# Aggregation of a graph layer: three sets of one-hot and sum bank, the next one-hot made ahead, one sum per thousand edges

## The chip, the cores and the metric

The kernel runs on one core of one Trainium2 chip. The metric is the device time of one execution in microseconds, the median of several runs. TensorE (PE) multiplies matrices, VectorE (DVE), ScalarE (ACT) and GpSimd (POOL) compute on vectors, SyncE (SP) issues DMAs. Each engine runs its own list of instructions and waits on semaphores for the others.

## The reference

One layer over 12,500 nodes of 256 features with 200,000 edges, sorted by their target `dst`. The part that matters here is the graph attention:

```python
e = leaky_relu(proj_s[src] + proj_t[dst]) @ W_attn.T         # a score per edge
alpha = softmax of e over the edges of one src
agg = segment_sum(feature[src] * alpha[:, None], dst)        # a row of 256 per node
x = x + agg @ W_fc.T + b_fc + linear_attention(x)
x = x + mixture_of_experts(layernorm(x))
```

## The kernel before

The program runs in steps, one behind the other with a barrier between: `project`, `edges` (an index step, then `score`), `extent`, `reshift`, `aggregate`, `mix`, `experts`. Two of them are changed.

`score` goes over 400 chunks of 500 edges: GpSimd gathers a row of 512 numbers for each edge, TensorE adds the target's projection by a one-hot product, ScalarE and VectorE make the score. ScalarE also makes the one-hots of the chunk two ahead (`hot_of_first`, and `hots_of_more` where the chunk's targets reach into further blocks of 128 nodes), and in `attend` does its share of the linear attention (a copy at n = 0, exponentials at n = 3 of every eight chunks).

`aggregate` does `segment_sum` over 200 windows of 1000 edges (125 partitions x `JA` = 8 columns). The nodes lie in 98 blocks of 128 in the tile `acc`. Since the edges are sorted, a window touches one block or a few; `T.plan_a` holds the first and the last block of each window, and how many further blocks came before it. The work of window w:

- SyncE loads its rows (1000 KB, one of four buffers `rows`) and low bits of `src` (250 KB). Before it reuses a buffer it waits for TensorE's sums of window w - 4 (`hot_used`).
- TensorE's `picking` (24 small products, three windows ahead) and VectorE's `weigh` (8 scans, two windows ahead) look up the log-sum of each edge's source; `exponent` writes `e_s`.
- ScalarE takes the exponential (`att`), scales the 8 columns of rows by it, and makes `low_hot` for window w + 3.
- VectorE's `relate` (L1386) subtracts the block's first row from `dst`. Then for each half k of the window: `add(k, ...)` (L1375) adds the bank `part[k]` of the block before to `acc`, and `one_hot(k)` (L1379) compares 512 elements. Half of `weigh` stands behind each.
- TensorE's `pair` (L1490) multiplies the 4 one-hots of half 0 with the rows into `part[0]`, waits, and the 4 of half 1 into `part[1]`. Each product of this type shows as two matrix instructions. For each further block of the window the whole pair is done again, in a loop.

So there are two one-hot tiles and two banks; a one-hot is made right before TensorE needs it, and `add` of a bank comes one pair late, behind the next pair's `relate`. VectorE's list is unrolled over 8 windows (`turn`, one loop turn), with a first and a last turn written apart, and at the loop's top reads the plan twice (L533).

Of the kernel before, what the change touches and what calls it, by code (L numbers as in the profile page):

```python
# [27 lines left out]
P = 128  # L28
# [516 lines left out]
def planned(eng, T, w):  # L545

    first, last, more = unpacked(eng, T, T.plan_a, w)
    if isinstance(w, int) and w == 0:
        return first, last, 0
    return first, last, T.nc.s_assert_within(more + w, 1, MOST, skip_runtime_bounds_check_because="the second pair is number 1 or later")  # L550

# [61 lines left out]
def score(nc, T):  # L613
# [5 lines left out]
    with ExitStack() as ctx:  # L619
# [158 lines left out]
        def _(act):  # L778
# [74 lines left out]
            def body(c, b, i, regs, ahead, t, n):  # L853
                if not isinstance(c, int) or c + 2 < NC:
                    hot_of_first(c + 2, (b + 2) % 4, i + (b + 2) // 4, regs)
                ahead()
                relu(c, b)
                if from_(c, 1):
                    exps(c - 1, b - 1)
                if not isinstance(c, int) or c + 4 < NC:  # L860
                    indices(c + 4, b)
                if not isinstance(c, int) or c + 2 < NC:
                    hots_of_more(c + 2, (b + 2) % 4, regs)
                attend(t, n)

# [371 lines left out]
def aggregate(nc, T):  # L1237

    NW = T.src.shape[0] // CA
    with ExitStack() as ctx:  # L1240
# [32 lines left out]
        low_ready, picked, blk_ready, log_ready = sem("low_ready"), sem("picked"), sem("blk_ready"), sem("log_ready")  # L1273
        e_ready, att_ready, rows_ready, rel_ready = sem("e_ready"), sem("att_ready"), sem("rows_ready"), sem("rel_ready")
        hot_ready, hot_used, cleared, added = sem("hot_ready"), sem("hot_used"), sem("cleared"), sem("added")
        pad_ready, acc_in, agg_out = sem("pad_ready"), sem("acc_in"), sem("agg_out")
# [5 lines left out]
        @block.sync  # L1282
        def _(sp):

            def lows(w, b):
                if from_(w, 4):
                    sp.wait_ge(low_ready, w - 3)
                    sp.sem_inc(T.passed, 1)
                sp.dma_start(low_b[:, b], T.low_flat[bass.ds(w * CA, CA)].partition_broadcast(P)).then_inc(low_in[b], 16)

            def load(w, b, i):
                if not isinstance(w, int) or w + 2 < NW:
                    lows(w + 2, (b + 2) % 4)
# [12 lines left out]

            end = sp.value_load(T.plan_a[0:1, NW:NW + 1], min_val=0, max_val=MOST)
            sp.wait_ge(added, ((end >> SHIFT) + NW) * 2 + 2)
# [15 lines left out]
        def _(dve):  # L1324
            dve.wait_ge(iota_ready, 1)
            dve.memset(acc[:, full, :], 0.0).then_inc(pad_ready, 1)
            dve.memset(part[0][:, 0:D], 0.0)
            dve.memset(part[1][:, 0:D], 0.0).then_inc(cleared, 1)
            dve.tensor_scalar(minus_lane[:], lane[:], -1.0, None, ALU.mult).then_inc(lane_ready, 1)
# [8 lines left out]
            dve.tensor_copy(look_b[:, 2], look_f[:]).then_inc(look_ready, 1)  # L1338
            dve.wait_ge(cleared, 1)

# [25 lines left out]

            def add(k, n, blk):

                if not isinstance(n, int) or n > 0:
                    dve.wait_ge(hot_used, n * 2 + (k - 1))  # L1370
                    dve.wait_ge(added, n * 2 + k)
                elif k:
                    dve.wait_ge(added, k)
                row = acc[:, bass.ds(blk, 1), :].rearrange("p a d -> p (a d)")
                dve.tensor_tensor(row, row, part[k][:, 0:D], ALU.add).then_inc(added, 1)  # L1375

            def one_hot(k):

                dve.tensor_tensor(hot[k][:], iota[:].unsqueeze(1).broadcast_to([R, J, P]),  # L1379
                                  rel[:, k * J:(k + 1) * J].unsqueeze(2).broadcast_to([R, J, P]), ALU.is_equal).then_inc(hot_ready, 1)  # L1380

            def relate(w, n, blk):

                if not isinstance(n, int) or n > 0:
                    dve.wait_ge(hot_ready, n * 2)
                dve.tensor_scalar(rel[:], dst_t[:, bass.ds(w * JA, JA)], first_row[:, bass.ds(blk, 1)], None, ALU.subtract).then_inc(rel_ready, 1)  # L1386

            def chunk(w, b, prev, span):
                first, last, n = span
                relate(w, n, first)  # L1390
                for k in range(2):
                    add(k, n, prev)
                    if k == 0:
                        dve.wait_ge(rel_ready, n + 1)
                    one_hot(k)
                    if not isinstance(w, int) or w + 2 < NW:
                        weigh(w + 2, b + 2, k)
                        if k:
                            exponent(w + 2, b + 2)
                with dve.If(first < last):  # L1400
                    with dve.Fori(1, last - first + 1) as d:
                        blk = nc.s_assert_within(first + d, 1, T.NB - 1, skip_runtime_bounds_check_because="it is at most last")
                        relate(w, n + d, blk)
                        for k in range(2):
                            add(k, n + d, blk - 1)
                            if k == 0:
                                dve.wait_ge(rel_ready, n + d + 1)
                            one_hot(k)

            def turn(w0):  # L1410
                prev = 0 if isinstance(w0, int) and w0 == 0 else planned(dve, T, w0 - 1)[1]
                span = planned(dve, T, w0)
                for t in range(8):
                    chunk(w0 + t, t % 4, prev, span)
                    prev = span[1]
                    if t < 7:
                        span = planned(dve, T, w0 + t + 1)

            dve.wait_ge(dst_in, 16)
            for w in range(2):  # L1420
                weigh(w, w, 0)
                weigh(w, w, 1)
                exponent(w, w)
            dve.wait_ge(acc_in, 32)
# [4 lines left out]
            prev = planned(dve, T, NW - 1)[1]  # L1429
            end = dve.value_load(T.plan_a[0:1, NW:NW + 1], min_val=0, max_val=MOST)  # L1430
            for k in range(2):
                add(k, (end >> SHIFT) + NW, prev)

# [36 lines left out]
        def _(pe):  # L1470
            pe.wait_ge(cleared, 1)
            pe.wait_ge(look_ready, 5)
# [12 lines left out]

            def pair(b, n):
                for k in range(2):
                    pe.wait_ge(hot_ready, n * 2 + (k + 1))
                    for t in range(J):
                        mm = pe.matmul(part[k][:, 0:D], hot[k][:, t], rows[:, b, k * J + t], start=t == 0, stop=t == J - 1)  # L1490
                    mm.then_inc(hot_used, 1)

            def chunk(w, b, i, span, ahead):
                first, last, n = span
# [690 lines left out]
```

## Time and profile before

| | |
|---|---|
| median of 3 runs | 6189.92 us (6187.65 to 6190.9) |
| profiled execution, time | 6191.58 us |
| profiled execution, span | 6189.5 us |
| busy over the span: PE, DVE, ACT, POOL | 83%, 63%, 43%, 43% |
| TensorE's clock, mean granted | 0.915 of full speed |
| `score` and what lies around it | about 260 to 3120 us |
| `aggregate` | about 3193 to 4860 us |
| `mix` and `experts` | 4860 us to the end |

The span runs from the first to the last instruction of the profiled execution. A busy share over the whole span mixes steps with different limits, so the steps are read apart. An idle time is written behind the instruction that ended it, with who released it; "issue" means that nothing the profile shows was waited for.

### The profile page before, as it was taken

The numbers are of one execution on the slowest core, as the hardware profiler recorded it, in microseconds if no ns is written. First come the engines' busy times: TensorE is split into PE (matmuls) and PEld (weight loads), VectorE is DVE, ScalarE is ACT, GpSimd is POOL, SyncE is SP. The second block draws the span as 40 slices with busy tenths as digits, with TensorE's granted clock in tenths as the row PEclk, the third lists the DMA queues.
The fourth block names the chain that finished last, engine by engine and source line by source line (L and its number), as shares of the span: only waits on it lengthen the run. The fifth ranks groups of instructions, "written<-read, shape, count | busy, mean of one in ns | idle before, by whom it ended". The sixth has DMA issues, their size and how long they took to land. (4 is left out here: it accounts for less than half of the span.)

```text
span 6189.5 us, 119151 instructions
## 1 busy us (share of the span) xinstructions
PE 5156.4 (83%) x26902; PEld 4165.8 (67%) x26903; DVE 3884.6 (63%) x15383; ACT 2679.5 (43%) x5162; POOL 2662.3 (43%) x2192
## 2 busy tenths in 40 slices
PE   8994888888899999999947787889989544499996
PEld 5553777777778877888836676677777444366664
DVE  4553888778777887787746566666767466333332
ACT  2221444444444544455547676666666211122221
POOL 0001788888778888878700000000000177444443
PEclk9997999999999999999979999999999655699998
DMA  4446999999999999999977766666666433344445
GB/s 130 126 122 192 273 283 282 282 285 287 281 279 287 287 282 280 285 282 286 282 195 168 166 158 151 150 147 153 147 147 142 136 97 95 107 84 79 80 84 130
DMA packets 948770, 1193.28 MB, mean 193 GB/s; under 512 B 314225, under 2 KB 772095, under 8 KB 948317
## 3 DMA queue, kind: packets, MB, share of 16 engines
q1 hardware_dynamic: 488664, 666.37, 39.8%
q0 software_dynamic: 413376, 464.45, 30.1%
q10 hardware_dynamic: 46532, 60.64, 3.3%
q14 instruction: 173, 1.41, 0.1%
q8 instruction: 25, 0.41, 0.0%
HBM read 848.44 MB, written 353.57 MB: 194 GB/s over the span
## 5 line engine op out<-in xcount | busy, mean ns | idle before, releaser
L770 POOL DMA_INDIRECT sc_src_p<-rows_table,sc_src_i x1600 | 1996.3, 1248 | 499.3 <-issue 454.1
L1490 PE MATMUL ag_part<-ag_rows,ag_hot 125*128 125x256 f32 x4752 | 1163.5, 398 | 244.3 <-DVE ag_hot L1379 242.7
L1490 PEld LDWEIGHTS ag_part<-ag_rows,ag_hot 125*128 125x128 f32 x4752 | 908.0, 197 | 433.0 <-DVE ag_hot L1379 315.0
L959 PE MATMUL sc_zt<-sc_src_p,all_ident 125*125 125x256 f32 x3200 | 796.0, 393 | 142.1 <-DMA sc_src_p<-rows_table,sc_src_i 141.8
L815 ACT ACTIVATE sc_z<-sc_zt 125x1024 f32<-125x1024 f32 x400 | 409.7, 1024 | 1141.6 <-PE sc_zt L959 1133.7
L884 PE MATMUL sc_zt<-ed_pt,sc_hot_first 128*125 x3200 | 788.6, 390 | 59.9 <-DVE sc_z L1055 31.5
L1055 DVE SCALAR_TENSOR_TENSOR sc_z<-sc_zt,sc_z 125x1024 f32<-125x1024 f32 x400 | 489.1, 1223 | 505.0 <-ACT sc_z L815 500.5
L959 PEld LDWEIGHTS sc_zt<-sc_src_p,all_ident 125*125 125x125 f32 x3200 | 607.1, 193 | 282.4 <-DMA sc_src_p<-rows_table,sc_src_i 190.6
L1623 POOL IOTA mx_eight_i<- 125x32 int32 x1 | 0.2, 168 | 1769.1 <-POOLq L67 1769.1
L884 PEld LDWEIGHTS sc_zt<-ed_pt,sc_hot_first 128*125 128x125 f32 x3200 | 591.9, 192 | 148.3 <-issue 70.0
L1455 ACT ACTIVATE ag_rows<-ag_rows,ag_att 125x256 f32<-125x256 f32 x1600 | 660.1, 495 | 18.5
L1064 DVE SCALAR_TENSOR_TENSOR sc_z<-sc_z,sc_w_attn 125x256 f32<-125x256 f32 x1600 | 586.9, 422 | 0.0
L1969 POOL DMA_INDIRECT sum_table<-ex_y,ex_token_i x204 | 317.5, 1557 | 488.9 <-DVE ex_y L2098 416.3
L993 DVE TENSOR_SCALAR sc_hot_blk<-sc_iota,sc_low,sc_ex 125x98 f32<-125x98 f32 x1600 | 482.0, 390 | 0.0
L1355 DVE SCALAR_TENSOR_TENSOR ag_junk<-ag_iota,ag_blk_f,ag_picks 125x98 f32<-125x98 f32 x1600 | 410.3, 313 | 85.9 <-PE ag_picks L1482 52.7
L891 PEld LDWEIGHTS sc_total<-sc_hot_blk,sc_hot_row 125*128 125x128 f32 x3200 | 429.7, 195 | 24.5 <-DVE sc_hot_blk L993 1.1
L891 PE MATMUL sc_total<-sc_hot_blk,sc_hot_row 125*128 125x98 f32 x3200 | 419.9, 275 | 1.0 <-DVE sc_hot_blk L993 1.0
L1379 DVE TENSOR_TENSOR ag_hot<-ag_iota,ag_rel 125x512 f32<-125x512 f32 x594 | 406.7, 685 | 0.0
L1482 PEld LDWEIGHTS ag_picks<-ag_look_b,ag_low_hot 128*125 128x125 bf16 x4800 | 311.8, 139 | 91.7 <-issue 66.7
L2013 PE MATMUL ex_yp<-ex_w,ex_hid 128*128 128x256 f32 x1632 | 365.6, 382 | 4.2
L1482 PE MATMUL ag_picks<-ag_look_b,ag_low_hot 128*125 128x98 bf16 x4800 | 311.4, 222 | 68.7 <-ACT ag_low_hot L1445 68.7
L2004 PE MATMUL ex_hp<-ex_xT,ex_w 128*128 128x512 f32 x816 | 360.4, 595 | 0.9 <-DVE ex_xT L2103 0.9
(243 smaller groups left out, 7070.4 us busy)
## 6 DMA issues: line engine op xcount, KB each, us to landing
spill<-sc_src_p SPq DMA_DIRECT2D x400, 448.0 KB
ag_rows<-spill SPq DMA_DIRECT2D x200, 896.0 KB
sc_dst_b<-dst_flat SPq DMA_DIRECT2D x400, 125.0 KB
ag_low_b<-low_flat SPq DMA_DIRECT2D x200, 250.0 KB, 6.5
ex_x<-lists SPq DMA_DIRECT2D x52, 520.0 KB
sc_src_p<-rows_table,sc_src_i POOLq DMA_INDIRECT x1600
rows_table<-pj_proj ACTq DMA_DIRECT2D x25, 896.0 KB
spill<-sc_src_p SPq DMA_DIRECT2D x400, 52.0 KB
```

What stands on the lines that cost most here:

```text
L770: pool.indirect_dma_start(out=src_p[:, b, j].rearrange("p a d -> p (a d)"), out_offset=None, in_=T.rows_table.rearrange("n a d -> n (a d)" ...
L815: act.activation(z[:, b % 2], zt[0:R, b % 2], ACT.Relu, scale=1.0 - SLOPE).then_inc(up_ready, 1)
L884: mm = pe.matmul(zt[0:R, b % 2, j, :], hot, pt[:, bass.ds(blk, 1), :].rearrange("p a d -> p (a d)"), start=start and j % 2 == 0, stop=Fals ...
L891: mm = pe.matmul(total[:, 0:T.NB], hot_row[:, b % 2, j], hot_blk[:, b % 2, j], start=False, stop=False, skip_group_check=True)
L959: mm = pe.matmul(zt[0:R, b % 2, j, :], T.ident[0:R, 0:R], src_p[:, b, j, 0, :], start=False, stop=False, skip_group_check=True)
L993: last = dve.tensor_scalar(hot_blk[:, b, j], iota[:, 0:T.NB], low[:, b, 1, j:j + 1], ex[:, b, j:j + 1], ALU.is_equal, ALU.mult)
L1055: dve.scalar_tensor_tensor(out=z[:, b2], in0=zt[0:R, b2], scalar=SLOPE, in1=z[:, b2], op0=ALU.mult, op1=ALU.add).then_inc(z_ready, 1)
L1064: last = dve.scalar_tensor_tensor(out=z[:, b2, j], in0=z[:, b2, j], scalar=1.0, in1=w_attn[0:R], op0=ALU.mult, op1=ALU.mult, accum_out=dot ...
L1355: last = dve.scalar_tensor_tensor(out=junk[:, j], in0=iota[:, 0:T.NB], scalar=blk_f[:, b % 2, j:j + 1], in1=picks[0:R, b % 2, h, t * T.NB: ...
L1455: last = act.activation(rows[:, b, j], rows[:, b, j], ACT.Copy, scale=att[:, b % 2, j:j + 1])
L1482: mm = pe.matmul(picks[0:R, b % 2, h, t * T.NB:(t + 1) * T.NB], low_hot[:, b % 2, at:at + R], look_b[:, n], start=n == 0, stop=n == 2)
L1490: mm = pe.matmul(part[k][:, 0:D], hot[k][:, t], rows[:, b, k * J + t], start=t == 0, stop=t == J - 1)
```

## The change

In `aggregate`:

- `hot` becomes three tiles of 1000 edges' one-hots, `part` three banks, `rel` three sets. Windows use set w % 2 for their first block, and set 2 for each further block.
- The one-hot of a window's first block is made one window ahead: chunk w of VectorE starts with `first_hot(w + 1)`. If the window has further blocks, the first one's one-hot (`more_hot`) follows it. Then both halves of `weigh` and `exponent`, then `add` of this window's own first block, then the adds of further blocks.
- One comparison of 1024 elements replaces two of 512; one sum over 8 columns in one bank replaces two over 4; one `add` replaces two. `add` waits for this window's sum (`hot_used`), no longer for the one before.
- VectorE waits for its last `add` (`added`) before the next `first_hot`, and for `relate` right before the comparison. A second `If`, one in it, and a loop for a third block and more are new in its list.
- TensorE waits on `hot_ready` once per window and `more_hot_ready` once per further block.
- SyncE's row load waits on `hot_ready` (the one-hot of window w - 2 made), and no longer reads the plan.
- Two clearing memsets and the two adds at the end go.

In `score`, ScalarE does `attend` ahead of `hots_of_more` and no longer behind it.

```diff
@@ score, ScalarE body
+                attend(t, n)
                 if not isinstance(c, int) or c + 2 < NC:
                     hots_of_more(c + 2, (b + 2) % 4, regs)
-                attend(t, n)
...
-        rel = sb("rel", [R, JA])
+        rel = sb("rel", [R, 3, JA])
...
-        hot = [sb(f"hot{h}", [R, J, P]) for h in range(2)]
-        part = [ps(f"part{h}", [P, 512]) for h in range(2)]
+        hot = [sb(f"hot{h}", [R, JA, P]) for h in range(3)]
+        part = [ps(f"part{h}", [P, 512]) for h in range(3)]
...
@@ aggregate, SyncE
-                    used = sp.value_load(T.plan_a[0:1, bass.ds(w - 3, 1)], min_val=0, max_val=MOST)
-                    sp.wait_ge(hot_used, ((used >> SHIFT) + (w - 3)) * 2)
+                    sp.wait_ge(hot_ready, w - 1)
...
@@ aggregate, VectorE
+            def add(bank, n, blk):
+
+                dve.wait_ge(hot_used, n + 1)
                 row = acc[:, bass.ds(blk, 1), :].rearrange("p a d -> p (a d)")
+                dve.tensor_tensor(row, row, part[bank][:, 0:D], ALU.add).then_inc(added, 1)
+
+            def relate(w, bank, blk):
+
+                return dve.tensor_scalar(rel[:, bank], dst_t[:, bass.ds(w * JA, JA)], first_row[:, bass.ds(blk, 1)], None, ALU.subtract)
+
+            def one_hot(bank):
+
+                return dve.tensor_tensor(hot[bank][:], iota[:].unsqueeze(1).broadcast_to([R, JA, P]),
+                                         rel[:, bank].unsqueeze(2).broadcast_to([R, JA, P]), ALU.is_equal)
+
+            def first_hot(w, bank, blk):
+
+                relate(w, bank, blk).then_inc(rel_ready, 1)
+                dve.wait_ge(rel_ready, w + 1)
+                one_hot(bank).then_inc(hot_ready, 1)
+
+            def more_hot(w, more, d, blk):
+
+                m = T.nc.s_assert_within(more + d, 1, MOST, skip_runtime_bounds_check_because="d is 1 or more")
+                relate(w, 2, blk).then_inc(more_rel_ready, 1)
+                dve.wait_ge(more_rel_ready, m)
+                dve.sem_inc(T.passed, 1)
+                one_hot(2).then_inc(more_hot_ready, 1)
+
+            def chunk(w, b, span, after):
+                first, last, more, n = span
+                if from_(w, 1):
+                    dve.wait_ge(added, n)
+                if after is not None:
+                    first_hot(w + 1, (b + 1) % 2, after[0])
                 with dve.If(first < last):
+                    more_hot(w, more, 1, nc.s_assert_within(first + 1, 1, T.NB - 1, skip_runtime_bounds_check_because="it is at most last"))
+                if not isinstance(w, int) or w + 2 < NW:
+                    weigh(w + 2, b + 2, 0)
+                    weigh(w + 2, b + 2, 1)
+                    exponent(w + 2, b + 2)
+                add(b % 2, n, first)
+                with dve.If(first < last):
+                    dve.wait_ge(added, n + 1)
+                    add(2, n + 1, nc.s_assert_within(first + 1, 1, T.NB - 1, skip_runtime_bounds_check_because="it is at most last"))
+                    with dve.If(last - first > 1):
+                        with dve.Fori(2, last - first + 1) as d:
+                            blk = nc.s_assert_within(first + d, 2, T.NB - 1, skip_runtime_bounds_check_because="it is at most last")
+                            dve.wait_ge(added, n + d)
+                            more_hot(w, more, d, blk)
+                            add(2, n + d, blk)
 
             def turn(w0):
-                prev = 0 if isinstance(w0, int) and w0 == 0 else planned(dve, T, w0 - 1)[1]
                 span = planned(dve, T, w0)
                 for t in range(8):
...
+                    w = w0 + t
+                    after = planned(dve, T, w + 1) if not isinstance(w, int) or w + 1 < NW else None
+                    chunk(w, t % 4, span, after)
+                    span = after
...
@@ aggregate, TensorE
+            def pair(b, bank):
+                for j in range(JA):
+                    mm = pe.matmul(part[bank][:, 0:D], hot[bank][:, j], rows[:, b, j], start=j == 0, stop=j == JA - 1)
+                mm.then_inc(hot_used, 1)
...
                 pe.wait_ge(rows_ready, w * 2 + 2)
-                pair(b, n)
+                pe.wait_ge(hot_ready, w + 1)
+                pair(b, b % 2)
                 with pe.If(first < last):
                     with pe.Fori(1, last - first + 1) as d:
-                        pair(b, n + d)
+                        m = nc.s_assert_within(more + d, 1, MOST, skip_runtime_bounds_check_because="d is 1 or more")
+                        pe.wait_ge(more_hot_ready, m)
+                        pe.sem_inc(T.passed, 1)
+                        pair(b, 2)
```

## Rows read from the trace of the kernel before

**Rows 1.** Windows view, score and aggregate: length, busy us of PE, PEld, DVE, ACT, POOL, clock, DMA share, GB/s.

```profile
260.00:3120.00 2860.00, 2534.78 (x12784) 2125.13 (x12782) 2152.61 (x7767) 1257.98 (x2485) 2011.20 (x1627) 0.96 0.94 264
3193.00:4860.00 1667.00, 1415.26 (x9480) 1203.62 (x9480) 1097.07 (x5049) 1104.57 (x2190) 0.00 (x0) 0.94 0.64 152
```

**Rows 2.** Waits in aggregate, 3193 to 4860 us: us in total, times, longest.

```profile
DVE ag_rel L1386 <- issue: 369.5, 208, 13.0
...
PE ag_part L1490 <- DVE ag_hot L1379: 242.7, 167, 11.2
```

**Rows 3.** Timeline of VectorE over windows of one block each: start, length in us.

```profile
3322.35 0.17 DVE L1365 TENSOR_TENSOR ag_e_s<-all_e,ag_log_sum 125x8 f32<-125x8 f32 x1
3323.90 0.23 DVE L1386 TENSOR_SCALAR ag_rel<-ag_dst_t,ag_first_row 125x8 f32 x1 [1.37 <-issue]
...
3324.54 0.68 DVE L1379 TENSOR_TENSOR ag_hot<-ag_iota,ag_rel 125x512 f32<-125x512 f32 x1
3325.14 0.17 DVE L1346 CAST ag_blk_f<-all_src_low 125x8 f32 x1
3325.51 0.32 DVE L1355 SCALAR_TENSOR_TENSOR ag_junk<-ag_iota,ag_blk_f,ag_picks 125x98 f32<-125x98 f32 x1 [0.21 <-DVE ag_blk_f L1346]
...
3326.46 0.42 DVE L1375 TENSOR_TENSOR ag_acc<-ag_acc,ag_part 128x256 f32 x1
3326.80 0.69 DVE L1379 TENSOR_TENSOR ag_hot<-ag_iota,ag_rel 125x512 f32<-125x512 f32 x1
...
3328.57 0.17 DVE L1365 TENSOR_TENSOR ag_e_s<-all_e,ag_log_sum 125x8 f32<-125x8 f32 x1
3330.47 0.23 DVE L1386 TENSOR_SCALAR ag_rel<-ag_dst_t,ag_first_row 125x8 f32 x1 [1.74 <-issue]
```

**Rows 4.** Timeline of TensorE's weight loads over a window of two blocks.

```profile
4741.47 1.63 PEld L1482 LDWEIGHTS ag_picks<-ag_look_b,ag_low_hot 128*125 128x125 bf16 x24
4743.01 3.33 PEld L1490 LDWEIGHTS ag_part<-ag_rows,ag_hot 125*128 125x128 f32 x16
4746.81 3.32 PEld L1490 LDWEIGHTS ag_part<-ag_rows,ag_hot 125*128 125x128 f32 x16 [0.47 <-DVE ag_hot L1379]
4750.16 1.63 PEld L1482 LDWEIGHTS ag_picks<-ag_look_b,ag_low_hot 128*125 128x125 bf16 x24
```

**Rows 5.** Timeline of ScalarE: two starts without a wait; two around a two-block window.

```profile
3213.47 0.21 ACT L1451 ACTIVATE ag_att<-ag_e_s 125x8 f32<-125x8 f32 x1
3219.20 0.21 ACT L1451 ACTIVATE ag_att<-ag_e_s 125x8 f32<-125x8 f32 x1
...
3335.43 0.21 ACT L1451 ACTIVATE ag_att<-ag_e_s 125x8 f32<-125x8 f32 x1 [0.81 <-DVE ag_e_s L1365]
3343.86 0.21 ACT L1451 ACTIVATE ag_att<-ag_e_s 125x8 f32<-125x8 f32 x1 [2.66 <-DVE ag_e_s L1365]
```

**Rows 6.** Groups of the whole run: busy us, mean ns, idle before, releaser.

```profile
L1055 DVE SCALAR_TENSOR_TENSOR sc_z<-sc_zt,sc_z 125x1024 f32<-125x1024 f32 x400 | 489.1, 1223 | 505.0 <-ACT sc_z L815 500.5 <-issue 3.9
...
L1386 DVE TENSOR_SCALAR ag_rel<-ag_dst_t,ag_first_row 125x8 f32 (+1 forms) x297 | 68.6, 231 | 409.1 <-issue 370.2 <-DVE ag_hot L1379 38.9
```

**Rows 7.** VectorE's sequencer (DVEq: min/median/max ns, first and last start), and first instructions, at loop turns.

```profile
L1426 DVEq COMPARE_BRANCH  x1: 69/69/69, 3295.0 to 3295.0; - x1
L1426 DVEq FUSED_REGOPS  x1: 92/92/92, 3298.0 to 3298.0; - x1
...
L533 DVEq TENSOR_LOAD <-all_plan_a x2: 303/307/311, 3298.1 to 3298.8; - x2
...
3304.69 0.23 DVE L1386 TENSOR_SCALAR ag_rel<-ag_dst_t,ag_first_row 125x8 f32 x1 [9.99 <-issue]
...
4022.85 0.23 DVE L1386 TENSOR_SCALAR ag_rel<-ag_dst_t,ag_first_row 125x8 f32 x1 [5.34 <-issue]
```

**Rows 8.** DMA view of aggregate: code packets, MB, share; a load's KB and us to landing.

```profile
q14 instruction: 144, 1.18, 0.2%
...
ag_low_b<-low_flat SPq DMA_DIRECT2D x193, 250.0 KB, 6.5
```

More of the change, by code:

```diff
@@ L548, in planned @@
     if isinstance(w, int) and w == 0:
-        return first, last, 0
-    return first, last, T.nc.s_assert_within(more + w, 1, MOST, skip_runtime_bounds_check_because="the second pair is number 1 or later")
+        return first, last, 0, 0
+    return first, last, more, T.nc.s_assert_within(more + w, 1, MOST, skip_runtime_bounds_check_because="the second pair is number 1 or later")
 def by_four(eng, body, NC, tail):
@@ L1273, in aggregate @@
         low_ready, picked, blk_ready, log_ready = sem("low_ready"), sem("picked"), sem("blk_ready"), sem("log_ready")
-        e_ready, att_ready, rows_ready, rel_ready = sem("e_ready"), sem("att_ready"), sem("rows_ready"), sem("rel_ready")
-        hot_ready, hot_used, cleared, added = sem("hot_ready"), sem("hot_used"), sem("cleared"), sem("added")
+        e_ready, att_ready, rows_ready = sem("e_ready"), sem("att_ready"), sem("rows_ready")
+        rel_ready, more_rel_ready, hot_ready, more_hot_ready = (sem("rel_ready"), sem("more_rel_ready"), sem("hot_ready"),
+                                                                sem("more_hot_ready"))
+        hot_used, added = sem("hot_used"), sem("added")
         pad_ready, acc_in, agg_out = sem("pad_ready"), sem("acc_in"), sem("agg_out")
@@ L1307, in _ @@
             end = sp.value_load(T.plan_a[0:1, NW:NW + 1], min_val=0, max_val=MOST)
-            sp.wait_ge(added, ((end >> SHIFT) + NW) * 2 + 2)
+            sp.wait_ge(added, (end >> SHIFT) + NW)
             sp.sem_inc(T.passed, 1)
@@ L1326, in _ @@
             dve.memset(acc[:, full, :], 0.0).then_inc(pad_ready, 1)
-            dve.memset(part[0][:, 0:D], 0.0)
-            dve.memset(part[1][:, 0:D], 0.0).then_inc(cleared, 1)
             dve.tensor_scalar(minus_lane[:], lane[:], -1.0, None, ALU.mult).then_inc(lane_ready, 1)
@@ L1338, in _ @@
             dve.tensor_copy(look_b[:, 2], look_f[:]).then_inc(look_ready, 1)
-            dve.wait_ge(cleared, 1)
             def weigh(w, b, h):
@@ L1365, in exponent @@
                 dve.tensor_tensor(e_s[:, b % 2], T.e[:, bass.ds(w * JA, JA)], log_sum[:, b % 2], ALU.subtract).then_inc(e_ready, 1)
[L1367 to L1373, printed above, removed]
-                row = acc[:, bass.ds(blk, 1), :].rearrange("p a d -> p (a d)")
-                dve.tensor_tensor(row, row, part[k][:, 0:D], ALU.add).then_inc(added, 1)
@@ L1377, in one_hot @@
[L1377 to L1399, printed above, removed]
-                with dve.If(first < last):
[L1401 to L1408, printed above, removed]
+            def add(bank, n, blk):
+                dve.wait_ge(hot_used, n + 1)
+                row = acc[:, bass.ds(blk, 1), :].rearrange("p a d -> p (a d)")
+                dve.tensor_tensor(row, row, part[bank][:, 0:D], ALU.add).then_inc(added, 1)
@@ L1410, in turn @@
             def turn(w0):
-                prev = 0 if isinstance(w0, int) and w0 == 0 else planned(dve, T, w0 - 1)[1]
                 span = planned(dve, T, w0)
                 for t in range(8):
[L1414 to L1417, printed above, removed]
+                    w = w0 + t
+                    after = planned(dve, T, w + 1) if not isinstance(w, int) or w + 1 < NW else None
@@ L1423, in _ @@
                 exponent(w, w)
+            first_hot(0, 0, planned(dve, T, 0)[0])
             dve.wait_ge(acc_in, 32)
@@ L1428, in _ @@
             turn(NW - 8)
[L1429 to L1432, printed above, removed]
         @block.scalar
@@ L1470, in _ @@
         def _(pe):
-            pe.wait_ge(cleared, 1)
             pe.wait_ge(look_ready, 5)
@@ L1484, in picking @@
                     mm.then_inc(picked, 1)
[L1486 to L1491, printed above, removed]
+            def pair(b, bank):
+                for j in range(JA):
+                    mm = pe.matmul(part[bank][:, 0:D], hot[bank][:, j], rows[:, b, j], start=j == 0, stop=j == JA - 1)
+                mm.then_inc(hot_used, 1)
             def chunk(w, b, i, span, ahead):
-                first, last, n = span
+                first, last, more, n = span
                 if not isinstance(w, int) or w + 3 < NW:
```

## The prediction

> **What bounds the kernel now.** I first split the span with the windows view [rows 1]. In `score` the 16 DMA engines are 94% busy over 2860 us, and GpSimd, which issues the gathers, for 2011 us. In `aggregate` nothing is full: TensorE is busy for 1415 of 1667 us, VectorE for 1097, ScalarE for 1105. So the limit there is a chain through several engines, and waits have to be read. [Rows 2] show the one the change seems made for: TensorE stood 243 us before a sum until a one-hot was made. They show a larger one beside it: VectorE stood 369.5 us before `relate`, 208 times, for nothing the profile shows ("issue"). The reader is to see that VectorE makes TensorE wait, and that much of VectorE's own time is its sequencer's.
>
> The timelines tell how long a window lasts and who sets it. There are 200 windows and 297 `relate` [rows 6], so 97 windows have a second block; at most one each, I take it.
>
> One block (103 windows): from `e_s` to `e_s` 6.22 us, from `relate` to `relate` 6.57 us [rows 3]; the two kinds take turns, since the idle before `relate` is 1.37 or 1.74 us. Mean 6.40. VectorE has no other idle of note in them, so VectorE's chain sets them.
>
> Two blocks (97 windows): 8.43 us [rows 5] to 8.69 us [rows 4]. Mean 8.56. TensorE needs 1.54 us for `picking` and 3.35 us for each pair, 8.24 us, and waits 0.2 to 0.47 us. So TensorE all but fills them.
>
> Loop turns (22 of them between the turns' unrolled eights that matter): VectorE's sequencer branches back at 3295.0, its next instruction comes at 3298.0; it reads the plan twice, the second time at 3298.8, and `relate` follows at 3304.69 instead of some 1 us later [rows 7]. That is two stops, of 3.0 and about 5 us. The idle is 9.99 us there and 5.34 us in a turn where the second stop is short [rows 7]. The mean comes from the total: 369.5 us less the ordinary ones, which are 103 x 1.55 = 160 us and some 80 x 0.39 = 31 us (the gap between a `relate` and the work ahead when that was a two-block window's first), leave 179 us, so 8.1 us for each of 22 turns. What stops the sequencer is code being loaded: the instruction queue moved 144 packets, 1.18 MB [rows 8], 6 packets or 49 KB for each of the 24 turns, three pieces of two packets. Two of them stop the sequencer, the third comes behind other work.
>
> Check: 103 x 6.40 + 97 x 8.56 = 1489 us, and 22 x (8.1 - 1) = 156 us, together 1645 of the 1660 us in which the windows run.
>
> **Part 1: VectorE's chain in a one-block window.** By [rows 3], start to start. `relate` to the comparison: the comparison now waits for it at once, as the first scan does for the cast, 0.37 us. Comparison of 1024: 512 take 0.60 us to the next start; 1024 elements took 1223 ns elsewhere [rows 6] against 685, so 0.54 more, 1.14. Cast to scan 0.37. Four scans 0.95, eight 1.90. Last scan to `e_s`: 1.77 - 0.60 - 0.95 = 0.22. `e_s` to `add`: 0.20. `add` to the next `relate`: `add` now stands where `e_s` stood, ahead of the same branch and read of the plan, so 1.55 or 1.90. Sum 5.75 or 6.10, mean 5.93: **0.47 us less**, 103 times, 48 us. The branch of the new first `If` is worked off by the sequencer while the comparison runs (1.2 us); without that cover it costs some 0.2 us each. ScalarE has its own floor: 5.73 us from one exponential to the next without any wait [rows 5]. It lies under the sum, closely. TensorE needs 1.54 + 3.35 = 4.9.
>
> **Part 2: a two-block window.** The wait that replaces the one removed is on `more_hot`. From TensorE's last product of a window: `add` of the further block after 0.1 us, `relate` 1.55 to 1.90 later, 0.37 + 1.14 for the next first one-hot, 0.37 and 1.22 for the further one, 0.1 to signal: 4.85 to 5.20 us. TensorE meanwhile does `picking` and the first pair, 4.89 us, and then the further pair, 3.35 us, and 0.1. So 8.3 to 8.65 us, mean 8.45: **0.11 us less**, 97 times, 11 us. VectorE's own work there is 5.93 + 0.37 + 1.14 + about 0.6 for the second `add` = 8.0, just below. If the one-hot chain is 0.5 us longer than I count, this becomes a loss of 40 us; if it is hidden wholly, the floor is 8.3 and the gain 25 us.
>
> **Part 3: the loop turns.** The stops stay in VectorE's chain, and being one one-hot ahead buys TensorE little: it can do 4.9 us of work, then `picking` needs the next scans, and the next `add` needs that. But where the second stop falls is a matter of how the code lies. Today it comes six instructions behind the jump, the worst place: the next piece is asked for and needed at once. The diff lengthens the list ahead of the loop (eight unrolled chunks, each some 15 to 20 instructions longer by my count of the source), so the place moves. A piece needed more than 5 us after the jump, of a turn of some 60, is hidden as the third one is today. So I take the second stop away and keep the first at 3.0 to 4.5 us, 4.0 with the trace's spread: per turn 4.0 + 1.0 ordinary = 5.0 instead of 8.1, **3.1 us less**, 22 times, 68 us. Bounds: it stays (0), or another piece stops as well (+5 us a turn, +110 us), since the loop's code grows by a quarter to a third.
>
> The Trainium skill (Runtime: NRT & Kernel Launch, Instruction fetch mechanics) says that an engine's instruction memory holds two blocks of 256 instructions, that the next block is fetched in sequence, and that a branch to code outside stalls. By that rule the jump's stop remains whatever the change does, and every turn fetches more blocks than before; it speaks for the slower rival as much as for the sum. The trace agrees with pieces and stops, by the packets and the two gaps above.
>
> **Part 4: priced at nothing.** SyncE's row load waits until the one-hot of window w - 2 is made, some 3.3 us into the chunk, where it had waited for TensorE's sum. A load lands 6.5 us after its issue [rows 8], about 10 us into the chunk; ScalarE needs the rows after the next chunk's `e_s`, at 11.9 us. The cover is 2 us; if it is gone, each microsecond late costs up to 103. Its plan read goes, on an idle queue. The memsets and the prologue's extra one-hot lie under the load of `acc`. In `score`, `attend` ahead of `hots_of_more` shifts ScalarE work of 1 us or so in two of eight chunks, on an engine busy for 1258 of 2860 us, under DMA engines at 94% [rows 1]: 0, bounds plus and minus 10 us.
>
> **Sum.** 48 + 11 + 68 = 127 us. The profiled execution took 6191.6 us, so 6064.6; the median of the runs is 1.7 us lower, so 6063.
>
> **Rivals.**
> - *Code stops as before* (0.20): the second stop falls near the jump again, or another takes its place. For: it is in every turn today. Against: one place in twelve. Gain 59 us, time 6131.
> - *More code, more stops* (0.10), the one on the slower side: the longer loop shows one more stop of 5 us beside the two of today, 22 x 5.1 = 112 us, less 59: 6243. It decides from 59 / 22 = 2.7 us more per turn.
> - *The new order costs what it saves* (0.06): both `If` branches and the tighter wait of `relate` and of `add` are not covered. 0.3 us in each of 200 windows, 60 us, and the stops of today: 6190, no change.
> - *The further one-hot is the new wait* (0.08): 0.5 us longer in 97 windows, stops mended: 6063 + 49 = 6112.
> - *More than the sum* (0.06): the first stop shrinks too, or TensorE's clock, which is 0.94 on average in the step [rows 1], stays up because it stands less: 6020.
> - The sum as counted: 0.50.
>
> **Range and chances.** The forecast's own range is 6035 to 6100. With the first and fourth rival it reaches to 6150. Below 6030 and above 6150 lie about 2 in 10. A difference under 0.2%, 12 us, can't be told from none. Faster 0.50 + 0.20 + 0.08 + 0.06 = 0.84, same 0.06, slower 0.10.
>
> **What would show it.** 297 one-hots of about 1220 ns. Windows of one block of 5.75 and 6.1 us, those of two of 8.3 to 8.65. VectorE's "issue" before `relate` down to some 300 us with no stop of 9 us among them, one gap of 3 to 4.5 us at the loop's jump. TensorE's wait on one-hots below 150 us, nearly all at turns. `score` between the same times within 10 us. I am wrong if a second gap shows elsewhere in VectorE's turn, if ScalarE waits for rows, or if TensorE waits for the further one-hot for over 0.5 us in the median.

## The result and the profile after

The kernel after takes 6131.03 us (median of 4 runs, 6126.65 to 6135.65), the one before 6188.78 us beside it; the ratio is 0.9907, with an interval of 0.989 to 0.9925. That is 58 us less, where 127 were forecast. The profiled execution has a span of 6133.9 us against 6189.5.

The windows view of the kernel after, `score` and `aggregate`, columns as in [rows 1]:

```profile
260.00:3120.00 2860.00, 2535.58 (x12748) 2122.49 (x12747) 2149.32 (x7757) 1256.49 (x2483) 2019.53 (x1627) 0.96 0.94 264
3193.00:4860.00 1667.00, 1402.76 (x9557) 1213.90 (x9558) 1007.07 (x4518) 1110.62 (x2201) 4.06 (x14) 0.93 0.67 162
```

The busy times of `score` are as they were [rows 1]; its last instruction ended at 3128.8 us and not at 3115.2, but the kernels below with the order of before spread from 3114 to 3127 us. `aggregate` shrank: from TensorE's first sum to its last it takes 3212.4 to 4800.4 us, 1587.9 us, and took 3199.3 to 4855.9, 1656.6 us, before. That is 68.7 us less; the first sum came 13.1 us later in this execution, and 55.6 us is the difference of the spans. Over all kernels below, whose work ahead of `aggregate` is the same but for `score`'s order, the first sum falls between 3195 and 3212 us, so I compare the stage's length from here on.

Its waits, to be read against [rows 2]:

```profile
DVE ag_rel L1373 <- issue: 242.5, 106, 8.2
DVE ag_acc L1369 <- PE ag_part L1490: 163.5, 119, 6.5
PEld ag_picks L1484 <- DVE ag_junk L1353: 151.0, 89, 7.7
...
DVE ag_rel L1373 <- DVE ag_acc L1369: 86.9, 95, 1.0
PE ag_part L1490 <- DVE ag_hot L1377: 75.3, 16, 6.9
```

The two waits of [rows 2] fell: "issue" by 127 us, TensorE's wait for a one-hot from 242.7 to 75.3. Three others stand beside them: VectorE's add waits for the sum, TensorE's lookup for the scans, and `relate` for the add. The last is in part a change of name. It is idle time at the same place as "issue", and the two together are 329 us.

**Windows of one block.** VectorE's timeline over one, as in [rows 3]:

```profile
3328.31 0.17 DVE L1363 TENSOR_TENSOR ag_e_s<-all_e,ag_log_sum 125x8 f32<-125x8 f32 x1
3328.53 0.42 DVE L1369 TENSOR_TENSOR ag_acc<-ag_acc,ag_part 128x256 f32 x1
3329.89 0.23 DVE L1373 TENSOR_SCALAR ag_rel<-ag_dst_t,ag_first_row 125x8 f32 x1 [0.93 <-DVE ag_acc L1369]
3330.15 1.23 DVE L1377 TENSOR_TENSOR ag_hot<-ag_iota,ag_rel 125x1024 f32<-125x1024 f32 x1
3331.29 0.17 DVE L1344 CAST ag_blk_f<-all_src_low 125x8 f32 x1
3331.66 0.32 DVE L1353 SCALAR_TENSOR_TENSOR ag_junk<-ag_iota,ag_blk_f,ag_picks 125x98 f32<-125x98 f32 x1 [0.20 <-DVE ag_blk_f L1344]
...
3333.81 0.17 DVE L1363 TENSOR_TENSOR ag_e_s<-all_e,ag_log_sum 125x8 f32<-125x8 f32 x1
```

From `e_s` to `e_s` 5.50 us, less than the 5.93 forecast. From the add to `relate` it is 1.36 us, where 1.55 or 1.90 had been carried over from [rows 3]. The profile puts the end of this gap down to the add. The sequencer's rows in the same stretch show the branch and the read of the plan in it all the same, behind the start of the add at 3328.53:

```profile
L1407 DVEq COMPARE_BRANCH  x1: 56/56/56, 3328.6 to 3328.6; - x1
L533 DVEq TENSOR_LOAD <-all_plan_a x1: 315/315/315, 3328.8 to 3328.8; - x1
```

Before, two further register instructions stood ahead of the branch, and every other window had the longer gap of 1.90 us; both are gone. `relate` to the comparison is 0.26, not 0.37.

This window is one of the shortest. In the turn before, which has windows of one block alone, `e_s` follows `e_s` after 5.47, 5.48, 5.77, 5.64, 5.83, 5.49 and 6.03 us, because some adds wait a little for the sum; the mean is 5.67 us.

**Windows of two blocks.** TensorE's timeline over two of them, x32 being both pairs:

```profile
4686.16 1.54 PE L1484 MATMUL ag_picks<-ag_look_b,ag_low_hot 128*125 128x98 bf16 x24
4687.54 7.30 PE L1490 MATMUL ag_part<-ag_rows,ag_hot 125*128 125x256 f32 x32
4694.68 1.54 PE L1484 MATMUL ag_picks<-ag_look_b,ag_low_hot 128*125 128x98 bf16 x24
```

8.52 us from lookup to lookup, 8.45 forecast. From the first pair's start to the next lookup are 7.14 us; two pairs of 3.35 make 6.7, so the wait for the further one-hot is some 0.4 us.

**The jump back of VectorE's loop.** The sequencer's rows at one of the 22, as in [rows 7], and then VectorE's timeline behind it:

```profile
L1433 DVEq COMPARE_BRANCH  x1: 69/69/69, 3303.3 to 3303.3; - x1
L1433 DVEq FUSED_REGOPS  x1: 88/88/88, 3309.0 to 3309.0; - x1
...
L533 DVEq TENSOR_LOAD <-all_plan_a x2: 307/316/324, 3309.1 to 3309.8; - x2
```

```profile
3302.95 0.42 DVE L1369 TENSOR_TENSOR ag_acc<-ag_acc,ag_part 128x256 f32 x1
3310.94 0.23 DVE L1373 TENSOR_SCALAR ag_rel<-ag_dst_t,ag_first_row 125x8 f32 x1 [7.57 <-issue]
...
3315.09 0.42 DVE L1369 TENSOR_TENSOR ag_acc<-ag_acc,ag_part 128x256 f32 x1
...
3320.35 0.17 DVE L1363 TENSOR_TENSOR ag_e_s<-all_e,ag_log_sum 125x8 f32<-125x8 f32 x1
3323.06 0.42 DVE L1369 TENSOR_TENSOR ag_acc<-ag_acc,ag_part 128x256 f32 x1 [2.54 <-PE ag_part L1490]
```

The reader is to see two things. The stop behind the plan's second read is gone: `relate` follows 1.1 us after that read, where it took 5.9 [rows 7]. The stop at the jump has grown, 5.7 us instead of 3.0 (over the 22 jumps its mean is 5.0 us and its median 5.7, and 3.9 and 3.7 before). And the turn isn't over there: the second add behind the stop waits 2.54 us for TensorE. This is so in every turn: the longest wait of an add behind a jump is 2.2 to 4.0 us, 64 us over the 22, where it was 15 us in all before. TensorE's timeline is this:

```profile
3304.59 3.69 PE L1490 MATMUL ag_part<-ag_rows,ag_hot 125*128 125x256 f32 x16
3314.78 2.80 PE L1484 MATMUL ag_picks<-ag_look_b,ag_low_hot 128*125 128x98 bf16 x24 [6.51 <-DVE ag_junk L1353]
3317.38 5.53 PE L1490 MATMUL ag_part<-ag_rows,ag_hot 125*128 125x256 f32 x16
3322.74 1.54 PE L1484 MATMUL ag_picks<-ag_look_b,ag_low_hot 128*125 128x98 bf16 x24
3324.12 3.68 PE L1490 MATMUL ag_part<-ag_rows,ag_hot 125*128 125x256 f32 x16
```

It runs dry at 3308.3, 2.7 us before VectorE restarts, stands 6.51 us until the scans are done, and then does the lookup in 2.80 us and the pair in 5.53, against 1.54 and 3.69 later. It was granted 1.2 GHz from 3310.9 to 3321.1 us, which is this lookup and most of the pair, and 2.4 GHz before and after.

Code loading moved as many packets as before, 6 to a turn [rows 8], and row loads didn't get late:

```profile
q14 instruction: 144, 1.18, 0.3%
...
ag_low_b<-low_flat SPq DMA_DIRECT2D x196, 250.0 KB, 6.2
```

**The stage's account.** I take the windows at their length away from the jumps and see what is left. The mean over the third to the seventh window of each turn (115 windows) can be read from the starts of TensorE's first sums or from those of `e_s`: 7.47 or 7.43 us before, 7.10 or 7.15 after. The 199 window lengths between the first sum and the last are then

- before: 199 x 7.45 = 1482 us; left of 1656.6: 174 us, 7.9 for each of 22 turns;
- after: 199 x 7.12 = 1417 us; left of 1587.9: 171 us, 7.8 a turn.

So the windows gave some 65 us (56 by `e_s`, 74 by the sums) and the turns some 4, with the same spread of 10 us; forecast were 59 and a further 68. That the turns gained next to nothing is made up of three things, all read at the 22 jumps:

- the second stop, 71 us in all beyond the 1.1 us that `relate` takes after the plan's read in any case, is gone;
- the first stop grew from 86 to 111 us, 25 us lost;
- the adds behind the jumps wait 64 us and not 15, 49 us lost.

Together that is 3 us lost, which agrees with the 4 gained within the spread.

### The profile page after: what moved, and what is told of

It reads as the page before. It is cut to its first block and busy times, and to the rows that moved or that the text cites. A ratio compares the mean times of both kernels' runs of the same rounds, so it can differ in the third digit from the quotient of the medians.

```text
span 6133.9 us, 116681 instructions
## 1 busy us (share of the span) xinstructions
PE 5144.9 (84%) x26902; PEld 4173.2 (68%) x26903; DVE 3783.7 (62%) x14785; ACT 2676.6 (44%) x5162; POOL 2670.3 (44%) x2192
## 5 line engine op out<-in xcount | busy, mean ns | idle before, releaser
L1490 PE MATMUL ag_part<-ag_rows,ag_hot 125*128 125x256 f32 x4752 | 1122.8, 393 | 75.3 <-DVE ag_hot L1377 75.3
L815 ACT ACTIVATE sc_z<-sc_zt 125x1024 f32<-125x1024 f32 x400 | 409.7, 1024 | 1154.1 <-PE sc_zt L959 1131.5
L1484 PE MATMUL ag_picks<-ag_look_b,ag_low_hot 128*125 128x98 bf16 x4800 | 327.5, 227 | 188.3 <-ACT ag_low_hot L1448 99.4
L1377 DVE TENSOR_TENSOR ag_hot<-ag_iota,ag_rel 125x1024 f32<-125x1024 f32 x297 | 364.0, 1225 | 21.7 <-DVE ag_rel L1373 12.3
```

The lines of the kernel that those rows point to most:

```text
L1484: mm = pe.matmul(picks[0:R, b % 2, h, t * T.NB:(t + 1) * T.NB], low_hot[:, b % 2, at:at + R], look_b[:, n], start=n == 0, stop=n == 2)
L1490: mm = pe.matmul(part[bank][:, 0:D], hot[bank][:, j], rows[:, b, j], start=j == 0, stop=j == JA - 1)
```

## The experiments

Theory A comes from taking every one-block window of the kernel after at 5.50 us, which is one of the shortest: the windows gained over 90 us, and in the new order a turn of VectorE's loop costs more than in the old one at the same stops. Theory B: the windows gained what was forecast, the turns nothing. Theory C: the order alone makes the turn dearer, and not TensorE's clock.

**1 and 2. Loops of four windows instead of eight, in either kernel.**

```diff
-                for t in range(8):
+                for t in range(4):
...
-            with dve.Fori(1, NW // 8 - 1) as i:
-                turn(i * 8)
-            turn(NW - 8)
+            with dve.Fori(1, NW // 4 - 1) as i:
+                turn(i * 4)
+            turn(NW - 4)
```

> The kernel before with VectorE's list in aggregate unrolled over 4 windows and not over 8; same work. Its loop's code is then about half as long. Theory A (in the changed kernel the windows gained more than forecast, about 95 us, and the loop turns gave a part of it back): if the shorter list stays loaded, all stops at turns go, which cost 22 turns some 7.5 us each in the kernel before: about 6189 - 165 = 6025 us. Theory B (the windows gained the 59 us forecast, the turns cost the same as before): the same 6025 for this kernel; it serves as the base for the next. If half the list is loaded anew in each of 48 turns: above 6200.

> The changed kernel with VectorE's list unrolled over 4 windows. With the turns' stops gone, what is left of the change is the windows alone. Theory A: 95 us under before_turn4, about 5930 us. Theory B: 59 us under it, about 5966 us.

The kernel before so changed: 6043.48 us, ratio 0.9754 (0.9738 to 0.977). The kernel after: 6002.44 us, 0.9689 (0.9672 to 0.9706). The stops are gone in both. From the branch to the next instruction of the sequencer it is 0.3 us at each of the 47 jumps. The DMA view of the second shows it too, 13 packets of code instead of 144:

```profile
q14 instruction: 13, 0.11, 0.0%
```

and its timeline, with an ordinary `relate` and the one behind a jump:

```profile
3267.03 0.23 DVE L1373 TENSOR_SCALAR ag_rel<-ag_dst_t,ag_first_row 125x8 f32 x1 [1.06 <-issue]
...
3273.74 0.23 DVE L1373 TENSOR_SCALAR ag_rel<-ag_dst_t,ag_first_row 125x8 f32 x1 [2.10 <-issue]
```

A jump now costs one us in place of six or more. Between these two the diff is worth 41 us (0.9689 / 0.9754 = 0.993), less than the 95 of theory A and the 59 of theory B. The stages are 1508.4 and 1461.6 us, 47 us apart. The base has changed as well: in the kernel before with loops of four, one-block windows take 6.2 us and no longer 6.22 and 6.57 in turn, which is 17 us over 103 windows. With these, the 59 us of theory B come to 42, so this pair speaks for its window gain and against theory A's. The jumps cost the same in both, 1.0 to 1.1 us above an ordinary `relate` (2.54 us of idle time for 1.4 before, 2.10 for 1.06 after).

The loops of eight cost 146 us more than this in the kernel before (6188.78 less 6043.48) and 129 us more in the kernel after (6131.03 less 6002.44): by this way too the turns gained only some 17 us, the 17 of the windows of 6.57 us among them.

**3. The new order of `score` alone.**

```diff
+                attend(t, n)
                 if not isinstance(c, int) or c + 2 < NC:
                     hots_of_more(c + 2, (b + 2) % 4, regs)
-                attend(t, n)
```

> The kernel before with only ScalarE's order in score changed. Both theories: no change, 6189 within 10 us. If this order is worth something, it is part of the 58 us measured.

6197.93 us, ratio 1.0005 (0.9995 to 1.0014). This part is worth nothing, as forecast.

**4. The kernel before, its loop shifted.**

```diff
+            for _ in range(48):
+                dve.sem_inc(T.passed, 1)
             dve.memset(acc[:, full, :], 0.0).then_inc(pad_ready, 1)
```

> The kernel before with 48 semaphore instructions put ahead of VectorE's loop in aggregate, which moves where its code lies by about as much as the change does; no work is added in the loop. The forecast's part 3: the second stop behind the jump goes, 3.1 us per turn, about 6189 - 70 = 6120 us. Rival: the first stop grows as it did in the changed kernel (5.0 us in the mean and not 4.1), about 20 us of that are lost, 6140 us. If the place of the code means nothing: 6189.

6127.96 us, ratio 0.9886 (0.9869 to 0.9902): 48 small instructions ahead of the loop gain 1.1%, no less than the whole change (0.9%; the intervals overlap). The sequencer at a jump, and the timeline of VectorE behind it:

```profile
L1428 DVEq COMPARE_BRANCH  x1: 69/69/69, 3303.6 to 3303.6; - x1
L1428 DVEq FUSED_REGOPS  x1: 92/92/92, 3307.6 to 3307.6; - x1
...
L533 DVEq TENSOR_LOAD <-all_plan_a x2: 303/307/311, 3307.7 to 3308.4; - x2
```

```profile
3309.53 0.23 DVE L1388 TENSOR_SCALAR ag_rel<-ag_dst_t,ag_first_row 125x8 f32 x1 [6.19 <-issue]
...
3315.96 0.23 DVE L1388 TENSOR_SCALAR ag_rel<-ag_dst_t,ag_first_row 125x8 f32 x1 [1.43 <-issue]
```

The second stop is gone (1.1 us from the plan's second read to `relate`), and the alternation of 1.37 and 1.74 us [rows 3] with it: most windows of one block are 6.23 us. The first stop grew here too, to 106 us over the 22 jumps from 86. The stage is 1590.8 us, the windows make 199 x 7.37 = 1466, and 124 us are left, 5.7 a turn. So the forecast that the second stop hung on the code's place, and was worth some 3 us a turn, is shown in the old order, and so is the growth of the first stop. With loops of eight and first stops of 106 and 111 us, the new order is worth nothing: 6128 against 6131. Without stops it was worth 41 us (experiment 2).

**5, 6 and 7. TensorE's clock kept up over the stop.** Products into a bank that nobody reads, once a turn, at the place where TensorE runs dry: in the kernel after behind the first pair of the turn, in the kernel before ahead of that pair, behind the lookup.

```diff
+        warm = ps("warm", [P, 512])
...
+            calls = [0]
+
+            def fill():
+
+                if calls[0] and calls[0] % 8 == 0:
+                    for _ in range(10):
+                        pe.matmul(warm[:, 0:D], T.ident[0:R, 0:P], T.src_t[:, 0:D], start=True, stop=True)
+                calls[0] += 1
...
                 pair(b, b % 2)
+                fill()
```

> The changed kernel with 10 products of 256 columns that nobody reads (4.3 us, into a bank of its own) in TensorE's list, once per turn of eight, behind the first pair of the turn, where TensorE otherwise runs out of work during VectorE's stop. Theory A (the turn costs more in the new order because TensorE comes out of the stop at half clock, does the next lookups in 2.8 us and the next pair in 5 us, and VectorE's add, which now waits for the same window's sum, then stands 2.5 us): the wait of 2.5 us behind each stop goes, 22 x 2.5 = 55 us less, about 6076. Theory C (the order alone is to blame: the lookups wait for scans, whatever the clock): no change, 6131, or up to 20 us slower where the filler is longer than the stop.

> The same filler in before_pad48, the old order with one stop per turn, behind the first lookups of each turn of eight. Theory A: the old order hides the slow clock, since an add there waits for the pair before, so the filler gains little, at most 15 us under 6128. If the clock costs the old order as much as the new one: some 50 us less.

> The kernel after, with 14 products into a bank that nobody reads, behind TensorE's first pair of each turn of eight, instead of the 10 that ran already (6102 us); 14 fill TensorE's idle time of some 7 us up to 0.7 us. Theory A (the turn costs more in the new order mostly because TensorE leaves the stop at half clock): lookups behind the stop take 1.5 us instead of 2.8, the pair 3.4 instead of 4.9 to 5.7, and VectorE's wait of 2.5 us on that pair goes: some 2 us in each of 22 turns less, 6055 to 6080 us. Theory C (the order itself costs it; the clock is a small part, all of which 10 products have given back already): 6095 to 6110 us, and VectorE's add still waits two windows behind the stop.

With 10 products the kernel after takes 6101.85 us, ratio 0.9858 (0.9841 to 0.9874), and with 14, 6103.08, 0.9861 (0.9843 to 0.9879). The shifted kernel before with 10 takes 6132.15 us, 0.9906 (0.9889 to 0.9923), no gain. TensorE's time at 1.2 GHz behind the 22 jumps, by the clock in the trace, was 154 us after, 27 with 10 products and none with 14; in the shifted kernel before 123 and 24. VectorE's stops stayed as they were (111 and 112 us). So the half clock cost 29 us in the new order (6131.03 less 6101.85) and nothing in the old, as theory A has it. With 14 products, TensorE's timeline and then VectorE's at one jump:

```profile
3294.43 5.78 PE L1500 MATMUL ag_warm<-all_src_t,all_ident 125*128 125x256 f32 x26
...
3301.64 1.59 PE L1485 MATMUL ag_picks<-ag_look_b,ag_low_hot 128*125 128x98 bf16 x24 [1.00 <-DVE ag_junk L1354]
3303.06 3.69 PE L1491 MATMUL ag_part<-ag_rows,ag_hot 125*128 125x256 f32 x16
```

```profile
3297.80 0.23 DVE L1374 TENSOR_SCALAR ag_rel<-ag_dst_t,ag_first_row 125x8 f32 x1 [8.10 <-issue]
...
3301.94 0.42 DVE L1370 TENSOR_TENSOR ag_acc<-ag_acc,ag_part 128x256 f32 x1
...
3307.43 0.42 DVE L1370 TENSOR_TENSOR ag_acc<-ag_acc,ag_part 128x256 f32 x1
```

Lookup and pair run at full speed and at this jump the late add is gone, yet the time is that of 10 products. Of what I expected of theory A (6055 to 6080) nothing came; theory C's number for this run stood (6095 to 6110). Its late add shrank: the longest waits of an add behind the 22 jumps make 64 us after, 30 with 10 products and 28 with 14, and 15 to 16 in every kernel of the old order.

The kernels side by side, in us; "left" is the stage less its windows, "first stops" and "add waits" are sums over the 22 jumps. What is left is good to some 10 us, by the two ways to read the windows.

| kernel | stage | windows | left | first stops | left less stops | add waits |
|---|---|---|---|---|---|---|
| before | 1656.6 | 1482 | 174 | 86, second 71 | 17 | 15 |
| before, shifted by 48 | 1590.8 | 1466 | 124 | 106 | 18 | 16 |
| the same, 10 products | 1587.5 | 1465 | 122 | 103 | 19 | 16 |
| after | 1587.9 | 1417 | 171 | 111 | 60 | 64 |
| after, 10 products | 1557.3 | 1418 | 139 | 111 | 28 | 30 |
| after, 14 products | 1560.9 | 1418 | 143 | 112 | 31 | 28 |

In the old order a turn costs its stops and 17 to 19 us over all turns, in the new one 60. Of these 42 us more, 1.9 a turn, the clock is some 30, and the rest goes with the add waits that stay at full clock. I take these waits for its cause, by their size alone.

**8. One-hots not made ahead**, on the after kernel with loops of four:

```diff
-                if after is not None:
-                    first_hot(w + 1, (b + 1) % 2, after[0])
+                first_hot(w, b % 2, first)
...
-            first_hot(0, 0, planned(dve, T, 0)[0])
...
-                    sp.wait_ge(hot_ready, w - 1)
+                    sp.wait_ge(hot_ready, w - 2)
```

> after_turn4 with the one-hot of a window's first block made at the start of its own chunk, and not one window ahead; one comparison of 1024, one sum and one add per block as in the changed kernel. Theory A (making it ahead is what lets one sum per thousand edges pay): TensorE waits for each one-hot and VectorE for each sum; a one-block window is 1.36 + 0.26 + 1.23 + 3.4 + 0.2 = 6.5 us and not 5.5, a two-block one about 9.9 and not 8.5: 103 + 136 us more, about 6240. Rival (fewer, larger instructions are what pays, the order is worth little): within 20 us of 6002.

6386.19 us, ratio 1.0317 (1.03 to 1.0335): 384 us slower than with it, where 240 were expected. Its waits:

```profile
DVE ag_acc L1369 <- PE ag_part L1488: 507.0, 223, 7.3
PE ag_part L1488 <- DVE ag_hot L1377: 425.4, 199, 3.1
```

VectorE waits for the sum of the same window and TensorE for its one-hot, in turn. Since the add waits for its own window's sum, making the next one-hot ahead is what carries the new order; sets, banks and the single sum alone would lose.

**9. No code for a third block, and a shift.** No window of these inputs has a third block.

```diff
+            for _ in range(96):
+                dve.sem_inc(T.passed, 1)
...
-                    with dve.If(last - first > 1):
-                        with dve.Fori(2, last - first + 1) as d:
-                            blk = nc.s_assert_within(first + d, 2, T.NB - 1, skip_runtime_bounds_check_because="it is at most last")
-                            dve.wait_ge(added, n + d)
-                            more_hot(w, more, d, blk)
-                            add(2, n + d, blk)
```

> The changed kernel, turns of eight, without the code of the loop for a window's third block (no window of these inputs has one, so the work done is the same; it leaves out what other inputs would need), and with 96 semaphore instructions ahead of the loop. The loop's code falls from about 540 to about 430 instructions. If the stops come from code that does not stay loaded between turns, and the shorter list at this place stays: no stop at a turn, 22 x 10 us less than 6131, about 5915 to 5970. If it is loaded anew all the same: 6131 within 20 us.

6103.85 us, ratio 0.986 (0.9844 to 0.9877), 27 us less than the kernel after and outside both expectations. All 22 stops stay, 102 us in all for 111, median 5.5 us, with 123 packets of code for 144. The stage is 1562.9 us, its windows 199 x 7.00 = 1392 (25 us less) and 171 us are left as after: the shorter list pays mostly in the windows. Code and place were changed at once, so which of the two did it stays open.

How long the lists between two jumps are can be told from the instructions executed in a turn, as the trace has them with their semaphore instructions. Here they are 361 in a turn without further blocks and 8 more for each further block, so some 425 when all eight windows have one. In the kernel before it is 400 and about 15 for each, so some 520. In the kernel before with loops of four it is 257 in a turn whose four windows all have one; after, 221, and four loops for a third block that never run, which I put at 15 instructions each from the compiled program, so some 280. The kernel after has such loops beside its 443, which makes some 560.

**10. The kernel after, its loop shifted by 216**, edit as in experiment 4.

> The kernel after, with 216 semaphore increments ahead of VectorE's loop (a few us of work, once). The diff made the list ahead of the loop about 39 instructions longer by count; 216 more bring the loop's top back to the place it had before, counted in blocks of 256. Theory A (the 58 us of the change are the second stop that went with a shift of code; in the old order a shift of 48 gained 67 us by itself): the second stop of about 4 us comes back in each of 22 turns, 60 to 90 us slower than after, 6190 to 6220 us, so that the change would be worth nothing or less at the old place. Theory B (the second stop went because the new list is ordered otherwise, and the gain is the change's own): within 15 us of the after kernel, 6131.

6160.97 us, ratio 0.9944 (0.9931 to 0.9958): 30 us slower than the kernel after, between the two theories. The DMA view, and `relate` behind the same jump:

```profile
q14 instruction: 166, 1.36, 0.3%
```

```profile
3308.89 0.23 DVE L1375 TENSOR_SCALAR ag_rel<-ag_dst_t,ag_first_row 125x8 f32 x1 [8.70 <-issue]
```

One packet more is loaded in each turn (166 for 144) and the stop's median is 6.3 us instead of 5.7, but the 22 stops together are only 3 us longer (114 for 111). The stage is 1618.5 us, 31 more than after: some 14 in the windows (199 x 7.19) and some 17 in the turns. What lengthened them beyond the stops is not shown. The place of the code thus matters in the new order too; at this one the change is worth 0.6%, not 0.9%. But the second stop of [rows 7] did not come back, so I can't say that it went by the shift alone and not by the other order of the first few instructions.

## Why the prediction was wrong

The forecast was 6063, the result 6131. The rival with that very number (the stops stay, the windows gain 59) had the windows about right, but its reason is not what happened: the second stop went. That the total of the turns stayed all the same is a coincidence of three terms.

- **Part 1**, one-block windows: 5.50 us at best and 5.67 in the mean of a turn, not 5.93. The gap ahead of `relate` had been carried over at 1.55 or 1.90 us and is 1.36 (0.36 less in the mean), and `relate` to the comparison 0.26 (0.11 less). By experiment 4, 17 us of the gain (6.40 to 6.23) a mere shift gives too.
- **Part 2**, two-block windows: 8.5 us where several follow each other, as forecast. Parts 1 and 2 together were 59 us and are some 65.
- **Part 3** is the step that failed. It priced a turn as VectorE's idle time alone: 8.1 us down to 5.0, 68 us gained. Its premise held, the second stop went and gave 71 us. Two things did not. The first stop was kept at 4.0 us and is 5.0 in the mean, 25 us lost against its 3.9 before, in the old order at a shifted place as well (experiment 4). And the turn was ended at `relate`. In the new order the lookup waits for the scans, the sum for the lookup, and the add for that same sum, so a stop of VectorE comes back to it two windows later, at TensorE's half clock: 49 us of waits, of which 29 to 30 are the clock (experiment 5). I had written that TensorE can do 4.9 us of work and that the next add needs what follows, and put no price on it. The term measured is some 4 us gained, 64 us from where it was put.
- "The loop's code grows by a quarter to a third" was a misjudged count: 7% by the compiled program. The packets of code for a turn stayed at six.
- **Part 4** held: `score`'s order is worth nothing (experiment 3), and no row load is late: ScalarE has no wait for rows among those over the stage.
- Of what was to show it, the 297 one-hots and TensorE's wait below 150 us came as said. "Issue" below 300 us came by its name alone, as 87 us of the same gap are now put down to the add. `score` ended 13.6 us later in this execution, and not within 10. "One gap of 3 to 4.5 us" came as one gap, but of 2.9 to 6.4.

Sum: 65 + 4 = 69 us in the stage, and 58 in the medians. The largest gain beside the diff lay in the stops: loops of four take 6002 us, 129 less than the kernel after.

## What to carry to other kernels

Where an engine's sequencer stops at a loop's jump, first shorten the loop until the code queue stands still, and compare two versions only with their stops equal: here a shift of code was worth as much as the change. Take the length of a window as a mean over many, away from the jumps: a single one of 5.50 us, where the mean was longer, was enough to misplace 30 us. A tighter handover (an add that waits for its own sum) makes the steady window shorter and every hiccup dearer; follow a stop through the next two or three windows, to the other engine and back, before it is priced.

## What the hardware showed

- VectorE's stop at a jump back lasted 2.8 to 7.0 us in lists of some 520 and 560 instructions, stayed at some 425, and was not there at 257 and some 280. Where it ends between 280 and 425, no run here shows. The Trainium skill (Runtime: NRT & Kernel Launch, Instruction fetch mechanics) says that a taken branch forces a fetch where its target lies outside the window of two blocks, of 256 instructions each. The 6 packets of 8 KB to a turn agree with fetches at every jump; the list of some 425 would fit that window by its length, and stopped all the same, so by the trace a length below two blocks is not enough.
- 48 instructions of 21 ns each, run once, moved the whole kernel by 1.1%; 216 moved the other one by 0.5% the other way.
- TensorE ran out of work at 3308.3 us, was granted 1.2 GHz from 3310.9 to 3321.1, through a lookup and into the pair behind it, and 2.4 GHz again after. With 14 dummy products in the gap it kept 2.4 at all 22 jumps. 10 of them gave back 29 us where its sum was waited for and nothing where it was not.
